# A decoder layer on one core: a merged setup, a boundary between stages without its store waits, and an expert layer in three fp32r products

### What is the reference?

```python
top_v, top_i = jax.lax.top_k(xt @ w_g, TOP_K)                      # 2 of 8 experts
...
exp_batches = jnp.einsum('tec,td->ecd', sec_mask, xt)              # 640 rows of 128 for each expert
h = jax.nn.gelu(jnp.einsum('ecd,edf->ecf', exp_batches, c_fc), approximate=False)   # 128 -> 512
exp_out = jnp.einsum('ecf,efd->ecd', h, c_proj)                    # 512 -> 128
out = cb_weight.reshape(T, N_EXP * cap) @ exp_out.reshape(N_EXP * cap, d)
```

### What was edited?

There are three parts. In the setup, each group of weights has a semaphore of its own, the identity is made first, and the first batch's x is transposed and split there (the class `Turned`, whose functions the self-attention block also calls for the later batches); the setup's PSUM tiles are views of the banks that the attention blocks use. At the boundary of self- and cross-attention, SP no longer waits for the last stores before the block ends; it waits for them in the cross block, ahead of the loads of the values. In the expert block, the first layer is no longer one fp32 product: rows and weights are each split into a high and a low fp32r part and multiplied in three products (high by high, high by low, low by high). VectorE makes the four parts for the next expert in between the tiles that it weighs. In the loop of the cross block, the second step has a function of its own (the same function, except on SP).

```diff
@@ -128,12 +131,12 @@
 
         @block.sync
         def _(sp):
-            sp.dma_start(wq[:], I["wq"]).then_inc(loaded_self, 16)
-            sp.dma_start(wku[:], I["wk_up"]).then_inc(loaded_self, 16)
-            sp.dma_start(wvu[:], I["wv_up"]).then_inc(loaded_self, 16)
-            sp.dma_start(wo[:], I["wo"].rearrange("(h p) n -> p h n", p=P)).then_inc(loaded_self, 16)
-            sp.dma_start(wkd[:], I["wk_down"]).then_inc(loaded_self, 16)
-            sp.dma_start(C["wvd"][:], I["wv_down"]).then_inc(loaded_self, 16)
+            sp.dma_start(wq[:], I["wq"]).then_inc(wq_in, 16)
+            sp.dma_start(wku[:], I["wk_up"]).then_inc(up_in, 16)
+            sp.dma_start(wvu[:], I["wv_up"]).then_inc(up_in, 16)
+            sp.dma_start(wkd[:], I["wk_down"]).then_inc(down_in, 16)
+            sp.dma_start(C["wvd"][:], I["wv_down"]).then_inc(down_in, 16)
+            sp.dma_start(wo[:], I["wo"].rearrange("(h p) n -> p h n", p=P)).then_inc(wo_in, 16)
             sp.dma_start(cq[:], I["Wq"]).then_inc(loaded, 16)
             sp.dma_start(ckv[:], I["Wkv"]).then_inc(loaded, 16)
             sp.dma_start(C["xall"][:], I["x"].rearrange("b (n p) d -> p (b n) d", p=P)).then_inc(loaded, 16)
@@ -143,18 +146,19 @@
         def _(pool):
 
             pool.dma_start(C["xs"][:], I["x"][0].rearrange("(n p) d -> p n d", p=P)).then_inc(C["x_in"], 16)
+            pool.memset(C["ident"][:], 0.0).then_inc(consts, 1)
+            pool.wait_ge(consts, 1)
+
+            pool.affine_select(out=C["ident"][:], in_=C["ident"][:], compare_op=ALU.not_equal, fill=1.0, base=0,
+                               pattern=[[-1, P]], channel_multiplier=1).then_inc(consts, 1)
             pool.memset(zero[:], 0.0).then_inc(consts, 1)
             pool.memset(empty[:, :, 0:D + 1], 0.0).then_inc(consts, 1)
             pool.memset(empty[:, :, D + 1:ROW], 1.0).then_inc(consts, 1)
-            pool.memset(C["ident"][:], 0.0).then_inc(consts, 1)
             pool.memset(C["mask"][:], 0.0).then_inc(consts, 1)
             pool.memset(C["ones"][:], 1.0).then_inc(consts, 1)
...
-            pool.wait_ge(consts, 8)
-
-            pool.affine_select(out=C["ident"][:], in_=C["ident"][:], compare_op=ALU.not_equal, fill=1.0, base=0,
-                               pattern=[[-1, P]], channel_multiplier=1).then_inc(consts, 1)
+            pool.wait_ge(consts, 9)
 
             pool.affine_select(out=C["mask"][:], in_=C["mask"][:], compare_op=ALU.is_ge, fill=MASKED, base=0,
...
@@ -178,18 +182,21 @@
 
         @block.tensor
         def _(pe):
-            pe.wait_ge(consts, 11)
-            pe.wait_ge(loaded_self, 16 * 6)
+            pe.wait_ge(consts, 2)
+            pe.wait_ge(wq_in, 16)
             for h in range(HS):
                 t = pe.transpose(pq[h // 4][:, h % 4, :], wq[:, h * D:(h + 1) * D], C["ident"][:])
                 if h % 4 == 3:
                     t.then_inc(turned, 1)
+            pe.wait_ge(up_in, 32)
             pe.transpose(pu[:, 0, :], wku[:], C["ident"][0:DL, 0:DL])
             pe.transpose(pu[:, 1, :], wvu[:], C["ident"][0:DL, 0:DL]).then_inc(turned, 1)
+            first.turn(pe, C["xs"], C["ident"])
             pe.wait_ge(copied, 3)
             for h in range(HS):
                 t = pe.matmul(pa[:, h, :], wqT[:, h, :], upT[:, 0, :], start=True, stop=True)
             t.then_inc(combined, 1)
+            pe.wait_ge(wo_in, 16)
             for h in range(HS):
                 t = pe.matmul(pv[DL * (h % REP):DL * (h % REP) + DL, h // REP, :], upT[:, 1, :], wo[:, h, :],
                               start=True, stop=True)
@@ -202,15 +209,16 @@
                 dve.tensor_copy(wqT[:, 4 * k:4 * k + 4, :], pq[k][:]).then_inc(copied, 1)
             dve.wait_ge(turned, 3)
             dve.tensor_copy(upT[:], pu[:]).then_inc(copied, 1)
+            first.low(dve)
+            dve.wait_ge(down_in, 32)
+            for c in range(4):
+                dve.wait_ge(down_high, 1 + c)
+                dve.tensor_tensor(C["wk_lo"][:, :, c * DL:(c + 1) * DL], wkd[:].rearrange("p (g l) -> p g l", l=DL),
+                                  f(C["wk_hi"][:, :, c * DL:(c + 1) * DL]), ALU.subtract).then_inc(low, 1)
             dve.wait_ge(combined, 1)
-            dve.wait_ge(loaded_self, 16 * 6)
             for c in range(2):
                 dve.wait_ge(high, 2)
                 dve.tensor_tensor(twice(C["aq_lo"], c), pa[:], f(twice(C["aq_hi"], c)), ALU.subtract).then_inc(low, 1)
-            for c in range(4):
-                dve.wait_ge(high, 3 + c)
-                dve.tensor_tensor(C["wk_lo"][:, :, c * DL:(c + 1) * DL], wkd[:].rearrange("p (g l) -> p g l", l=DL),
-                                  f(C["wk_hi"][:, :, c * DL:(c + 1) * DL]), ALU.subtract).then_inc(low, 1)
             dve.wait_ge(combined, 2)
             dve.tensor_copy(C["bo"][:], pv[:]).then_inc(low, 1)
 
@@ -218,13 +226,14 @@
         def _(act):
             for k, name in enumerate(("ln_l_g", "ln_l_b", "ln_m_g", "ln_m_b")):
                 act.dma_start(C["gb"][:, k:k + 1], I[name].rearrange("(p a) -> p a", a=1)).then_inc(loaded, 16)
+            act.wait_ge(down_in, 32)
+            for c in range(4):
+                act.activation(C["wk_hi"][:, :, c * DL:(c + 1) * DL],
+                               wkd[:].rearrange("p (g l) -> p g l", l=DL), ACT.Copy).then_inc(down_high, 1)
+            first.high(act)
             act.wait_ge(combined, 1)
             for c in range(2):
                 act.activation(twice(C["aq_hi"], c), pa[:], ACT.Copy).then_inc(high, 1)
-            act.wait_ge(loaded_self, 16 * 6)
-            for c in range(4):
-                act.activation(C["wk_hi"][:, :, c * DL:(c + 1) * DL],
-                               wkd[:].rearrange("p (g l) -> p g l", l=DL), ACT.Copy).then_inc(high, 1)
 
 
...
@@ -310,6 +319,34 @@
         for k, (t, o) in enumerate(zip(tiles, outs), first):
             n, r = t.shape[0], k + self.n * again
             done.done(dve.tensor_scalar(o, t, self.mv[0:n, k, 0:1], self.root[0:n, r:r + 1], ALU.subtract, ALU.mult))
+
+
+class Turned:
+
+
+    def __init__(self, m, x_in):
+        self.x_in = x_in
+        self.xT = m.sb("xT", [P, T])
+        self.hi, self.lo = m.split("xTs", [P, T])
+        self.turned = Count(m.sem("x_turned"), 1, 0)
+        self.high_done = Count(m.sem("x_high"), 1, 0)
+        self.low_done = Count(m.sem("x_low"), 1, 0)
+        self.kept = Count(m.sem("x_kept"), 1, 0)
+
+    def turn(self, pe, xs, ident, b=0):
+        pe.wait_ge(self.x_in, 16 * b + 16)
+        for t in range(NT):
+            last = pe.transpose(self.ps[:, t * P:(t + 1) * P], xs[:, t, :], ident[:])
+        self.turned.done(last)
+
+    def high(self, act, b=0):
+        self.turned.now(act, b, 1)
+        self.high_done.done(act.activation(self.hi[:], self.ps, ACT.Copy))
+
+    def low(self, dve, b=0):
+        self.high_done.now(dve, b, 1)
+        self.low_done.done(dve.tensor_tensor(self.lo[:], self.ps, f(self.hi[:]), ALU.subtract))
+        self.kept.done(dve.tensor_copy(self.xT[:], self.ps))
 
 
...
@@ -581,14 +613,9 @@
                     sp.dma_start(C["vals"][b].rearrange("(s x) p k c -> x s p k c", x=2)[x, :, x * DH:x * DH + TAIL, FULL, :]
                                  .rearrange("s p c -> p s c"),
                                  vout[TAIL * b:TAIL * (b + 1), n % VOUTS, :].rearrange("p (s x c) -> p x s c", x=2, c=P)[:, x, :, :]
-                                 ).then_inc(v_kept[n % VOUTS], 16)
+                                 ).then_inc(tail_kept[min(b, 1)], 16)
             x1_done.now(sp, B - 1, NT)
             sp.dma_start(C["x1all"][:, B - 1, :, :], x1[:]).then_inc(x1_kept.sem, 16)
-
-            sp.wait_ge(stored, 16 * SETUP_STORES)
-            x1_kept.now(sp, B - 1, 16)
-            for k in range(VOUTS):
-                sp.wait_ge(v_kept[k], 16 * (len(range(k, B * FULL, VOUTS)) + (2 * B if k == n % VOUTS else 0)))
 
         @block.tensor
         def _(pe):
@@ -601,12 +628,8 @@
 
             def turn_x(b):
 
-                if b:
-                    maxed.now(pe, b * PB - 2, NT)
-                pe.wait_ge(x_in, 16 * b + 16)
-                for t in range(NT):
-                    last = pe.transpose(x_ps[:, t * P:(t + 1) * P], xs[:, t, :], C["ident"][:])
-                x_turned.done(last)
+                maxed.now(pe, b * PB - 2, NT)
+                first.turn(pe, xs, C["ident"], b)
 
             def keys(g):
...
@@ -942,7 +960,7 @@
                 elif r == 1:
                     row(p + 1)
                     if b + 1 < B:
-                        inputs_turned(b + 1)
+                        first.high(act, b + 1)
                     den_copy(p // 2)
...
@@ -1198,13 +1209,20 @@
                     load_pair_weights(sp, C, j % PAIRS, s, w_in[s])
                 if s:
                     o_done.before(sp, j, 1, 2)
+                    if first:
+                        for k in range(VOUTS):
+                            sp.wait_ge(C["v_kept"][k], 16 * len(range(k, B * FULL, VOUTS)))
```

(134 more changed lines are left out.)

### What does the profiler show before the change?

One profiled execution on the slowest core, in us unless ns is written; L12 is line 12 of the kernel. 1 busy time (PEld: TensorE's weight loads), 2 busy tenths in 40 slices (PEclk: granted clock), 3 DMA queues, 4 the chain that ended last, 5 costly groups with the idle time before them and its releaser, 6 DMA issues. The chain is left out here.

```text
span 958.7 us, 16610 instructions
## 1 busy us (share of the span) xinstructions
PE 828.1 (86%) x5488; PEld 505.9 (53%) x5488; DVE 641.0 (67%) x1061; ACT 459.0 (48%) x638; POOL 521.2 (54%) x363
## 2 busy tenths in 40 slices
PE   3777898986699999999999999999999988159980
PEld 3545565654456555655565555555555435147860
DVE  1656878676468788878887888788878547412325
ACT  1453656563456555555555565556565513113321
POOL 4121222120087868686868787778777814725452
PEclk9978999998899999999999999999999999569995
DMA  6990122222701110111011001101110010114324
GB/s 207 250 207 17 44 87 75 57 71 77 210 7 56 55 37 18 55 55 32 23 55 55 21 33 55 55 20 35 55 55 9 25 44 26 53 45 131 99 68 131
DMA packets 78394, 64.89 MB, mean 68 GB/s; under 512 B 5138, under 2 KB 66506, under 8 KB 78232
## 3 DMA queue, kind: packets, MB, share of 16 engines
q1 hardware_dynamic: 72632, 57.28, 21.4%
q0 software_dynamic: 3040, 6.11, 2.0%
q10 hardware_dynamic: 2688, 1.05, 0.4%
HBM read 35.59 MB, written 28.33 MB: 67 GB/s over the span
## 5 line engine op out<-in xcount | busy, mean ns | idle before, releaser
L1224 POOL TENSOR_TENSOR psum<-psum,probsx 128x1024 f32<-128x1024 f32 (+1 forms) x128 | 313.5, 2449 | 11.1
L402 DVE TENSOR_REDUCE halves<-mx 128x2 f32<-128x668 f32 x256 | 212.5, 851 | 72.3 <-PE mx L368 69.0
L1354 ACT ACTIVATE probsx<-sc 128x1024 f32<-128x1024 f32 x192 | 196.1, 1025 | 64.7 <-PE sc L1279 55.4
L1299 PE MATMUL sc<-probsx,v 128*64 128x512 f32 x640 | 154.8, 605 | 2.1 <-ACT probsx L1354 1.1
L1224 POOL TENSOR_TENSOR psum<-probsx 128x1024 f32<-128x1024 f32 x32 | 76.7, 2397 | 111.0 <-ACT probsx L1354 111.0
L1392 DVE RECIPROCAL rdenx<-denx 128x512 f32<-128x512 f32 x32 | 107.3, 3353 | 28.5 <-ACT denx L1364 28.5
L516 POOL TENSOR_SCALAR_AFFINE_SELECT probs<-probs 128x256 f32<-128x256 f32 x64 | 25.5, 410 | 138.6 <-ACT probs L895 138.6
L368 PE MATMUL mx<-ks,qs 64*128 64x334 f32 x512 | 84.1, 342 | 7.4 <-ACTq L238 7.4
L1299 PEld LDWEIGHTS sc<-probsx,v 128*64 128x64 f32 x640 | 39.3, 136 | 95.0 <-issue 69.6
L1273 PE MATMUL sc<-qs,ks 64*128 64x512 f32 x384 | 86.2, 441 | 0.4 <-ACT probsx L1354 0.4
L1277 PE MATMUL sc<-qs,ks 64*128 64x512 f32 x384 | 77.0, 392 | 0.0
(11 more groups left out here) (238 smaller groups left out, 1449.4 us busy)
## 6 DMA issues: line engine op xcount, KB each, us to landing
v<-vals SPq DMA_DIRECT2D x32, 384.0 KB, 3.6
vals<-vout SPq DMA_DIRECT2D x20, 512.0 KB, 3.3
w<-wpair SPq DMA_DIRECT2D x30, 256.0 KB, 3.9
xslots<-empty SPq DMA_DIRECT2D x16, 325.0 KB, 10.3
xe<-xslots SPq DMA_DIRECT2D x8, 325.0 KB, 3.3
yrows<-zero SPq DMA_DIRECT2D x4, 512.0 KB, 5.7
vals<-zero SPq DMA_DIRECT2D x4, 512.0 KB, 6.7
wf<-in_L_ffn_c_fc SPq DMA_DIRECT2D x8, 256.0 KB, 3.7
```

The source lines that it names most:

```text
L402: self.maxed.done(dve.tensor_reduce(self.halves[:, k, t, :], self.mx[k][:, :, 0:HALF], AX_X, ALU.max, negate=True))
L1224: summed.done(pool.tensor_tensor(psum[s][rows, :, :], probs[rows, :, 0, :] if c == 1 else psum[s][rows, :, :], probs[rows, :, c, :], ALU.add))
L1299: last = pe.matmul(o_ps[head[h], :], v[s][:, c, head[h]], probs[:, h, c, :], start=(c == 0), stop=(c == FULL - 1))
L1354: expd.done(act.activation(probs[rows, :, c, :], sc[c % 2][rows, :, :], ACT.Exp, scale=CROSS_SCALE))
```

### How long did it take before?

| | before |
|---|---|
| median of 3 runs | 962.56 us (959.31 to 963.07) |
| the profiled execution's own time | 960.5 us |
| its span | 958.7 us |
| TensorE matmul busy | 828.1 us (86%) |
| VectorE busy | 641.0 us (67%) |
| GpSimd busy | 521.2 us (54%) |
| ScalarE busy | 459.0 us (48%) |
| mean DMA rate over the span | 68 GB/s |
| self-attention's first projection starts | 22.99 us |
| granted clock 0 to 45 us / 250 to 780 us / 838 to 850 us / 862 to 930 us | 1.00 / 0.99 / 0.50 / 1.00 |

### What did the forecast say?

TensorE was taken to bound most of the span, with the change acting where it waits or its own work is long. Setup -7.5, boundary -2 and experts -1.5 were summed to -11 us from 962.56, giving 951.5 us, range 946.5 to 957.5.

### What happened to the run time?

Run time went down by 0.96%.

The kernel after takes 950.9 us (median of 5 runs, 950.47 to 952.56); the kernel before, run beside it, 959.31 us. The ratio is 0.9904, 95% interval 0.9889 to 0.9918: 9.2 us faster, give or take 1.4. The profiled executions, 960.5 us and 950.75 us with spans of 958.7 and 948.7 us, show 10 us.

A forecast was written before the change was run, and what follows sets the result against it.

The forecast's parts named there:

- Setup, forecast -7.5 us: Kernel start: a semaphore per load starts TensorE near 5 to 6 us, first projection near 15.5 instead of 22.99: -7.5 us.
- Boundary, forecast -2 us: Between self- and cross-attention: of TensorE's 7.44 us idle, SP's issuing of stores stays and the wait for landing goes: -2 us.
- Expert layer, forecast -1.5 us: Expert stage: faster fp32r products less VectorE's added work, -0.2 us for each of 8 experts, -1.5 us in all.
- string of splits: VectorE's added subtractions and weight passes between weighed tiles, ending about 0.5 us after TensorE could begin the next expert.
- The first layer's gain: Each expert's first layer: 16 passes in 4.54 us become 24 in 3.5, about -1.0 us, partly given back waiting for Gelu.
- The way in which it would have ended slower: Splits and late row load hold TensorE 1.5 us per expert (+12), setup gains 5, boundary nothing: about 969.5 us; slower: 0.03.

### Why was the prediction right or wrong?

**The outcome and its cause.** The kernel became 9.2 us faster (ratio 0.9904, 0.9889 to 0.9918), and the main cause is the setup: with the setup's part alone, the boundary and the expert layer as before, it took 953.01 us against 960.48, a ratio of 0.9915, which is 8.2 us. The prediction's total, 951.5 us, agrees with the 950.9 measured, but partly by chance: it took 11 us off a before of 962.56 (3 runs), where 9.2 came off a before of 959.31 (5 runs). Its misses also offset each other in part: the setup brought more than forecast, the expert layer less. Two of its three terms hold, the third doesn't.

**Setup, forecast -7.5 us: right, slightly too small.** It said that TensorE needs only wq and the identity and starts near 5 to 6 us, that x's transposes fill a wait, and that the first projection comes near 15.5. In the trace they are 5.07 and 14.62 (before: 10.41 and 22.99), 8.4 us, and 8.3 us of them still stand at the last transposes of self-attention, at 242 us (6.9 to 8.7 in the five traced kernels with this setup). Each part moves the first projection: with x's transposes and split put back behind the barrier it came at 17.97, so that they bring 3.35 us and the rest of the setup 5.0; with all six loads awaited at once it came at 17.64. The times say the same with less certainty, since their intervals overlap that of the full change at the edges: 953.57 us (ratio 0.9932 instead of 0.9904) and 953.65 us (0.9936).

**Boundary, forecast -2 us: right.** It said that SP goes on issuing its stores in the gap and that only their landing leaves it; the gap went from 7.44 to 5.57 us. With the waits put back the gap was 7.16 us and the kernel took 953.25 us, a ratio of 0.9922, 1.7 us more. The gap shows the term (5.54 to 5.60 us in five traced kernels without the waits, 7.16 to 7.44 in three with them); the time alone doesn't, as its interval overlaps that of the full change.

**Expert layer, forecast -1.5 us: wrong, it brings nothing.** The forecast had a first layer 1.0 us shorter in each expert and a string of splits on VectorE that gives most, but not all, of it back. With the expert stage of before put back, the new setup and boundary kept, the kernel took 949.71 us (ratio 0.9886, 0.9867 to 0.9904), so not more than the full change. In the traces the stage takes 87.71 us before, 87.54 with the old stage put back, and 88.05 after. Two steps of the sum failed:

- *The first layer's gain, forecast about -1.0 us for each expert.* It was -0.50 (4.38 to 3.88 us). The pass does take 0.145 us as forecast, and 24 of them are 3.48 us; but the forecast set these against 4.54 us, which is the busy time to the end of the last pass, where the next work starts at 4.38. The first pass of a run takes 0.25 us and not 0.145, twice in a layer (0.22 more), and TensorE waits about 0.17 us for ScalarE's Gelu before the third chunk, a wait that the forecast named but gave no size.
- *The first expert, left out of the sum.* TensorE's program waits for the low parts before any product. From the first transposes to the first product it took 2.40 us before (847.47 to 849.87) and 3.90 after (837.17 to 841.07): +1.5 us, paid once. Part of it is the program's order: VectorE waited 2.18 us for the first rows (836.36 to 838.54) with the weights already there, and made the weights' low part only behind the rows' high part, at 839.35. Made in that wait it would save about 0.6 us, an estimate from its step (839.35 to 839.95) that no run tried. The first layer of that expert is 1.1 us shorter (7.10 to 5.98 us to the next transposes) and pays most of it.

The other half of the term was right in kind and in size: VectorE's string of splits between the weighed tiles was forecast to end 0.5 us past TensorE's earliest next start. It cost 0.32 to 0.59 us for each later expert. With the splits cut to 16 columns the time from the first layer's end to the next expert's start went back from 5.44 to 4.99 us, and six turns, from the second expert's transposes to the eighth's, took 56.38 us where the full change takes 58.75. So for a later expert 0.50 us is won and about 0.4 given back; in the last of the six turns nothing is won, as TensorE waits 0.37 us for rows. The six turns together gain 0.1 us (58.85 to 58.75), and the first expert's extra 1.5 us finishes the account: +1.50 - 1.12 - 0.10 + 0.06 (from the last transposes to the result loads, 19.36 to 19.42) = +0.34 us, which is 88.05 - 87.71.

**The way in which it would have ended slower.** The way feared was a string of splits, with a late load of the next rows behind it, that holds TensorE 1.5 us for each expert. It did not come. The late row load did show, but small: behind the first expert TensorE waited for rows once in the kernel after, 0.37 us up to 905.80, and 0.49 us at the same place in the kernel with the store waits put back; in the two other traced kernels with the new expert stage the seventh expert's layer was not held there (3.78 and 3.79 us, against 4.30).

VectorE's two passes over the weights differ: 0.42 us for the copy and 0.68 for the subtraction of the same 128x512 in SBUF, where the prediction bounded both by 0.69. The Trainium skill, "VectorE: DVE Perf Modes", section "The perf-mode tier table (the rule you actually need)", has fp32 copies within SBUF at twice the plain rate and fp32 operations on two tensors at the plain one. The trace agrees with its direction (0.42 against 0.68).

### What carries over to other kernels?

In a chain of stages that depend on each other, what is taken from the start is kept to the end (8.4 us at the first projection, 8.2 in the time with the setup alone), within a microsecond or so from one execution to the next: a semaphore for each load and work moved from behind a barrier into a wait ahead of it gave 8 us of 960. A faster product on the engine that looks like the bottleneck gives only the part that its neighbours leave: count the consumer's pace (Gelu), what the producer must now add between its other duties, and the first turn, where the preparation has only the engine's own wait to hide in. Take the time between two starts, not the busy time, as the base of such a sum.

### What did the runs show of the hardware?

**The recorded clock and the rate of the products part in the first 30 us.** In the kernel after, fp32r products of 512 columns follow each other by 0.43 us at 15.18 to 16.89 us, while in the kernel before such products stepped by 0.23 us at 227.06 to 227.29; the granted clock of both stretches is recorded as 1.00. Windows of the kernel after (stretch us, its length, busy us and instructions of PE, PEld, DVE, ACT and POOL, granted clock, DMA share, GB/s):

```profile
14.60:17.50 2.90, 2.88 (x6) 1.83 (x6) 0.52 (x1) 0.60 (x1) 2.10 (x4) 1.00 1.12 301
```

and of the kernel with one wait for all loads, first where its 16 passes of 128x32 took 1.91 us, then where its products of 512 columns stepped by 0.43 us:

```profile
12.70:14.70 2.00, 2.00 (x22) 1.96 (x24) 1.05 (x2) 0.60 (x1) 0.00 (x0) 1.00 1.05 291
17.60:20.40 2.80, 2.76 (x6) 1.82 (x6) 0.40 (x1) 0.60 (x1) 2.01 (x4) 0.50 0.88 261
```

The 0.50 (1.2 GHz) fits the step of 0.43 us; the 1.00 (2.4 GHz) of the kernel after doesn't. Nor does it fit the 16 passes of 128x32, which took 3.46 us there, at 8.20 to 11.60, with a record of 1.00 as well. The Trainium skill, "TensorE: Matmul & The Clock Gate", section "Seeing it yourself", warns that the clock's trace events have been seen to be unreliable on trn2. These rows agree: near the start of a span, the step between equal products tells the rate, and the record doesn't.

**The same passes ran at two rates.** In the kernel that began its products at 9.65 us, the 16 passes of 128x32 from 12.77 us ran in 1.91 us. In the five that began at 4.9 to 5.1 us the same 16 passes took 3.46 us, and 3.62 us where a wait of about 0.56 us lay between, in the kernel before (begun at 10.41) and in the one with x's transposes put back (begun at 5.17). The fast rate was seen in one execution, and what decides it isn't settled by these runs. Its effect is up to 1.6 us in the setup, almost as large as the whole boundary term.

**ScalarE loads Gelu's table again and again.** In both kernels a load of 1.28 us stands ahead of the Gelu in the first expert of a turn of the loop, and holds TensorE for 1.09 us before and 1.28 after, in the third and the fifth expert. The faster first layer waits longer for it, though it is still 0.49 us shorter there (5.17 us in the third expert, against 5.66). Timeline of the kernel after:

```profile
862.98 1.28 ACT L1866 ACT_TABLE_LOAD   x1 [5.79 <-PE ps_h L1836]
...
865.03 0.41 PE L1834 MATMUL ps_h<-xeT_hi,wf_hi 128*128 128x320 f32 x1 [1.28 <-ACT oall L1866]
```
